# Second mixture of experts of a graph network: rows gathered by token lists made on chip, in place of a scatter of rows into expert tiles

**Profile.** The page is one execution under the profiler, slowest core; times in us unless marked ns, Lnnn a source line. Parts: engine busy times, 40 slices in busy tenths (PEclk is TensorE's granted clock), DMA queues, the critical chain, the costliest instruction groups (busy, mean ns, idle before and its releaser), DMA issues. The chain is left out here.

```text
span 2362.7 us, 32751 instructions
## 1 busy us (share of the span) xinstructions
PE 1822.1 (77%) x10540; PEld 1320.8 (56%) x10541; DVE 950.0 (40%) x2186; ACT 483.1 (20%) x1112; POOL 346.5 (15%) x426
## 2 busy tenths in 40 slices
PE   1698999968887670799911999999999644199991
PEld 1498999967887560466610444555444343066661
DVE  5656899956663241244332000100000354044444
ACT  1202888851110210121102000000000110022220
POOL 2101333310000005011110000000000005522220
PEclk9656999978999765899965999999999855599996
DMA  3101444430113402433156553444655042222226
GB/s 70 55 0 32 137 137 140 139 97 1 47 37 90 74 1 62 133 103 107 53 138 178 145 151 106 110 124 107 180 145 149 16 147 55 64 57 58 58 55 163
DMA packets 138502, 219.73 MB, mean 93 GB/s; under 512 B 40838, under 2 KB 113736, under 8 KB 138082
## 3 DMA queue, kind: packets, MB, share of 16 engines
q1 hardware_dynamic: 100990, 179.83, 28.0%
q0 software_dynamic: 32208, 33.02, 5.1%
q10 hardware_dynamic: 5212, 5.67, 0.8%
HBM read 139.98 MB, written 81.43 MB: 94 GB/s over the span
## 5 line engine op out<-in xcount | busy, mean ns | idle before, releaser
L1924 PE MATMUL bank_w<-strips_w,room_w 125*128 125x500 f32 (+1 forms) x700 | 266.1, 541 | 69.1 <-POOL strips_w L1812 67.1
L1924 PE MATMUL bank_w<-strips_w,later_w 125*128 125x500 f32 (+1 forms) x700 | 264.1, 538 | 3.1 <-DVE aggT_w L1985 1.6
L1924 PEld LDWEIGHTS bank_w<-strips_w,room_w 125*128 125x128 f32 x700 | 127.1, 191 | 210.4 <-issue 210.1
L1924 PEld LDWEIGHTS bank_w<-strips_w,later_w 125*128 125x128 f32 x700 | 126.0, 190 | 141.6 <-issue 139.7
L708 DVE TENSOR_TENSOR hot_b<-hot_b,marks 125x1512 bf16<-125x1512 bf16 (+1 forms) x175 | 150.9, 862 | 23.1 <-DVE hot_b L701 0.6
L801 PE MATMUL p_cw<-hot_b 125*125 125x252 bf16 x625 | 151.7, 278 | 7.3 <-DVE hot_b L708 1.9
L804 PE MATMUL p_cw<-hot_b 125*125 125x126 bf16 x1250 | 150.7, 220 | 0.0
L804 PEld LDWEIGHTS p_cw<-hot_b 125*125 125x125 bf16 x1250 | 145.4, 138 | 0.0
L737 POOL COPY degs_now<-marks 125x16 bf16 (+3 forms) x175 | 91.8, 525 | 332.1 <-PE p_cw L804 191.6
L1005 PE MATMUL p_agg<-xparts,counts 125*125 125x192 bf16 x1250 | 112.2, 252 | 14.1 <-PEq L63 14.1
L2337 PE MATMUL p_up_v<-w_all,xT_v 128*125 x232 | 113.9, 614 | 6.6 <-issue 4.3
(11 more groups left out here) (401 smaller groups left out, 2806.1 us busy)
## 6 DMA issues: line engine op xcount, KB each, us to landing
strips_w<-weights_dram SPq DMA_DIRECT2D x50, 875.0 KB
strips_w<-weights_dram SPq DMA_DIRECT2D x50, 492.2 KB
weights_dram<-h SPq DMA_DIRECT2D x100, 218.8 KB
w_f<-in_L_ffn_w_dram SPq DMA_DIRECT2D x16, 1024.0 KB
weights_dram<-h SPq DMA_DIRECT2D x75, 164.1 KB
w_all<-in_L_ffn_W_dram SPq DMA_DIRECT2D x16, 512.0 KB
rows_v<-placed_dram SPq DMA_DIRECT2D x58, 112.4 KB
y_u<-results_dram SPq DMA_DIRECT2D x10, 560.0 KB
```

The costliest lines, as they stand in the source:

```text
L1924: mm = nc.tensor.matmul(bank[2 * c + f][:, 0:k * P], rows[:, s, f * 128:(f + 1) * 128], strips[:, n % RING, lo:lo + k * P], start=(s == 0) ...
```

**Timings so far.**

| what | before |
|---|---|
| profiled execution, its own time | 2364.67 us |
| its span | 2362.7 us |
| busy: TensorE / VectorE / ScalarE / GpSimd | 1822.1 / 950.0 / 483.1 / 346.5 us |
| head of `second_gnn`, 1215 to 1235 us: moved by DMA | 265 GB/s |
| the same, 1235 to 1255 us / 1255 to 1287 us | 303 / 184 GB/s |
| results of the experts, first scatter / last scatter of 58 | 2070.18 / 2315.63 us |
| experts from 2150 to 2250 us: TensorE busy, granted clock | 97.17 us of 100, 1.00 |
| `combine_second`, first load | 2321.83 us |

**Computes.**

```
logits = xn @ Wr + br                       # 3125 x 8
top_vals, top_idx = jax.lax.top_k(logits, 2)
w = jax.nn.softmax(top_vals, axis=-1)
...
for e in range(8):
    h = gelu(xn @ W1[e] + b1[e])            # 256 -> 512
    y_e = h @ W2[e] + b2[e]                 # 512 -> 256
    y = y + y_e * w_full[..., e, None]
x = x + y
```

**Modification.** The clear of `placed2` at the head of `second_gnn` and the scatter of rows in `route_second` are gone, and so is `placed2`. `route_second` writes the normalised rows to DRAM (`xn`, 10 DMAs of SyncE) and makes, for each of the 58 tiles, the list of its tokens: VectorE splits each place into tile and lane, builds one-hot matrices of both in bfloat16 (in the room of `xT`, which is free by then), and 50 accumulating matmuls give, for every place, row and tile of its token; seven small operations make two index tables of it, `row_at` and `out_at`. In `second_experts` GpSimd gathers the rows of a tile by `row_at` with one indirect DMA (four buffers) and scatters the results by `out_at` (three buffers), the loops over tiles are written out, and `b2` of the tile's expert is added as the result leaves PSUM. The weighted bias of `route_second` is gone; `b2` is loaded to all partitions instead.

```diff
@@ second_gnn
             def _(pool):
-                clear_rows(nc, pool, zero, g.placed2.rearrange("n d -> (n d)"), cleared, clear_out)
                 for o, (i, chunks) in enumerate(ORDER):
...
@@ route_second, SyncE
-                sp.dma_start(b2[:], g.L1_ffn_b2).then_inc(small_in, 16)
+                sp.dma_start(g.b2_all[:], g.L1_ffn_b2[None, :, :].to_broadcast([P, NE, D])).then_inc(small_in, 16)
...
+                for m in range(T // 5):
+                    now = slice(m * 5, (m + 1) * 5)
+                    sp.wait_ge(rows_done, T + 5 * (m + 1))
+                    move(sp, g.xn.rearrange("(t p) d -> p t d", p=P)[:, now, :], xn[:, now, :], xn_out)
+                sp.wait_ge(xn_out, T // 5 * 32)
@@ route_second, GpSimd
-                for k in range(2):
-                    pool.wait_ge(places_ready, k + 1)
-                    if k:
-                        pool.wait_ge(scattered, 16 * T)
-                    nc.gpsimd.tensor_copy(rows[:, :, D], target[:, k, :]).then_inc(target_set, 1)
-                    pool.wait_ge(target_set, k + 1)
-                    for t in range(T):
-                        pool.indirect_dma_start(
-                            out=g.placed2, out_offset=bass.IndirectOffsetOnAxis(ap=place_at[:, k, t:t + 1], axis=0),
-                            in_=rows[:, t, :], in_offset=None, bounds_check=bound, oob_is_err=False).then_inc(scattered, 16)
-                pool.wait_ge(scattered, 2 * 16 * T)
@@ route_second, TensorE
+                pe.wait_ge(marked, 1)
+                for n in range(2 * T):
+                    mm = nc.tensor.matmul(bank[0][0:P, 0:2 * NT], lane_hot[:, n, 0:P], tile_hot[:, :, n, :],
+                                          start=(n == 0), stop=(n == 2 * T - 1))
+                mm.then_inc(listed, 1)
@@ route_second, VectorE
+                step(V.tensor_scalar(part[:], place[:], 1.0 / P, -(P // 2) / P, ALU.mult, ALU.add))
+                step(V.tensor_scalar_add(rest[:], part[:], ROUND))
+                step(V.tensor_scalar_add(part[:], rest[:], -ROUND))
+                step(V.scalar_tensor_tensor(out=rest[:], in0=part[:], scalar=float(-P), in1=place[:], op0=ALU.mult,
+                                            op1=ALU.add))
+                flat = lambda v: v[:].rearrange("p k t -> p (k t)")[:, :, None].to_broadcast([P, 2 * T, 2])
+                step(V.tensor_copy(tile[:], flat(part)))
+                step(V.tensor_scalar_add(lane[:], flat(rest), 1.0))
...
+                step(V.tensor_tensor(hot_of(0), wide(tile, NT),
+                                     pairs(number16[:]).to_broadcast([P, 2 * T, NT // 2, 2]), ALU.is_equal))
+                step(V.tensor_tensor(hot_of(1), hot_of(0), wide(which, NT), ALU.mult))
+                step(V.tensor_scalar(tile_hot[:, 0], tile_hot[:, 0], row_no[:, 0:1], None, ALU.mult))
+                V.tensor_tensor(lane_hot.rearrange("p n (h z) -> p n h z", z=2), wide(lane, C),
+                                pairs(g.iota[:P, 0:C]).to_broadcast([P, 2 * T, C // 2, 2]), ALU.is_equal).then_inc(marked, 1)
...
+                dve.wait_ge(listed, 1)
+                step(V.tensor_copy(free[:], bank[0][0:P, NT:2 * NT]))
...
+                step(V.tensor_scalar_max(g.row_at[:], second[:], 0.0))
@@ second_experts, GpSimd (ROWS, OUT = 4, 3)
+                def gather(i):
+                    if i >= ROWS:
+                        pool.wait_ge(x_turned, i - ROWS + 1)
+                    pool.indirect_dma_start(
+                        out=rows[:, i % ROWS, :], out_offset=None, in_=g.xn,
+                        in_offset=bass.IndirectOffsetOnAxis(ap=g.row_at[:, i:i + 1], axis=0), bounds_check=last_row,
+                        oob_is_err=False).then_inc(rows_in[i % ROWS], 16)
...
+                for i in range(ROWS):
+                    gather(i)
+                for i in range(NT):
+                    scatter(i)
+                    if i + ROWS < NT:
+                        gather(i + ROWS)
...
@@ second_experts, VectorE
+                def take_y(i):
+                    e = owner(dve, i)
+                    dve.wait_ge(down_done, i + 1)
+                    if i >= OUT:
+                        dve.wait_ge(y_out[i % OUT], 16 * (i // OUT))
+                    V.tensor_tensor(y[:, i % OUT, :], p_y[i % 2][0:P, 0:D],
+                                    g.b2_all[:, bass.ds(e, 1), :].rearrange("p a o -> p (a o)"), ALU.add).then_inc(y_ready, 1)
```

More of the change, by code:

```diff
@@ L2078, in route_second @@
         ps = lambda n: ctx.enter_context(nc.psum_tensor(unique(n), [128, 512], F32))
-        rows, xT = sb("rows_z", [P, T, D + 1], F32), sb("xT_z", [128, F, N], F32)
-        xn = rows[:, :, 0:D]
-        place_at, target = sb("place_at", [P, 2, T], U32), sb("target", [P, 2, T], F32)
+        xn, xT = sb("xn_z", [P, T, D], F32), sb("xT_z", [128, F, N], F32)
+        C = P + 1
+        marks = xT[0:P].rearrange("p f n -> p (f n)").bitcast(BF16)
+        lane_hot = marks[:, 0:2 * T * C].rearrange("p (n e) -> p n e", e=C)
+        tile_hot = marks[:, 2 * T * C:2 * T * (C + 2 * NT)].rearrange("p (k n i) -> p k n i", k=2, i=NT)
+        lane, tile = sb("lane_z", [P, 2 * T, 2], BF16), sb("tile_z", [P, 2 * T, 2], BF16)
+        which, number16 = sb("which_z", [P, 2 * T, 2], BF16), sb("number16_z", [P, NT], BF16)
+        row_no, free = sb("row_no_z", [P, 1], F32), sb("free_z", [P, NT], F32)
+        token, second = sb("token_z", [P, NT], F32), sb("second_z", [P, NT], F32)
+        part, rest = sb("part_z", [P, 2, T], F32), sb("rest_z", [P, 2, T], F32)
         stats, small = sb("stats_z", [P, T, 6], F32), sb("small_z", [P, 4, T], F32)
@@ L2239, in _ @@
                     step(V.tensor_tensor(totals[:, 0], hot[:, k], a[:], ALU.mult))
-                    step(V.tensor_reduce(place[:], totals[:, 0], AX.X, ALU.add))
-                    step(V.tensor_copy(place_at[:, k, :], place[:]))
-                    dve.sem_inc(places_ready)
+                    step(V.tensor_reduce(place[:, k, :], totals[:, 0], AX.X, ALU.add))
+                step(V.tensor_scalar(part[:], place[:], 1.0 / P, -(P // 2) / P, ALU.mult, ALU.add))
[6 more added lines that the diff above has]
+                step(V.tensor_scalar_add(lane[:], flat(rest), 1.0))
+                wide = lambda v, n: v[:, :, None, :].to_broadcast([P, 2 * T, n // 2, 2])
+                pairs = lambda v: v.rearrange("p (h z) -> p h z", z=2)[:, None]
+                hot_of = lambda k: tile_hot[:, k].rearrange("p n (h z) -> p n h z", z=2)
+                step(V.tensor_tensor(hot_of(0), wide(tile, NT),
[4 more added lines that the diff above has]
+                                pairs(g.iota[:P, 0:C]).to_broadcast([P, 2 * T, C // 2, 2]), ALU.is_equal).then_inc(marked, 1)
                 step(V.tensor_tensor(past[:], number[:, :, None].to_broadcast([P, NT, NE - 1]),
@@ L2253, in _ @@
                 step(V.tensor_tensor(g.shares[:, 1, :], ratio[:], g.shares[:, 0, :], ALU.mult))
[L2254 to L2265, removed]
+                dve.wait_ge(listed, 1)
+                step(V.tensor_copy(free[:], bank[0][0:P, NT:2 * NT]))
+                step(V.scalar_tensor_tensor(out=token[:], in0=free[:], scalar=float(P), in1=bank[0][0:P, 0:NT],
+                                            op0=ALU.mult, op1=ALU.add))
+                step(V.tensor_scalar(free[:], token[:], 0.0, PAST + 1, ALU.is_equal, ALU.mult))
+                step(V.tensor_scalar(second[:], token[:], float(N), -float(N), ALU.is_gt, ALU.mult))
+                step(V.scalar_tensor_tensor(out=g.out_at[:], in0=token[:], scalar=-1.0, in1=free[:], op0=ALU.add,
+                                            op1=ALU.add))
+                step(V.scalar_tensor_tensor(out=second[:], in0=token[:], scalar=-1.0, in1=second[:], op0=ALU.add,
+                                            op1=ALU.add))
+                step(V.tensor_scalar_max(g.row_at[:], second[:], 0.0))
 def second_experts(nc, g):
     M2 = F2 // 128
+    ROWS, OUT = 4, 3
     with stage(nc) as (ctx, sem):
@@ L2273, in second_experts @@
         ps = lambda n: [ctx.enter_context(nc.psum_tensor(unique(f"{n}{k}"), [128, 512], F32)) for k in range(2)]
[L2274 to L2277, removed]
+        rows, xT = sb("rows_v", [P, ROWS, D], F32), sb("xT_v", [128, 2, F, P], F32)
+        hidden = sb("hidden_v", [P, 2, F2], F32)
+        hidT, y = sb("hidT_v", [128, 2, M2, P], F32), sb("y_v", [P, OUT, D], F32)
         b1_rows, b1 = sb("b1_rows_v", [NE * M2, 128], F32), sb("b1_v", [128, NE, M2], F32)
         p_x, p_up, p_h, p_y = ps("p_x_v"), ps("p_up_v"), ps("p_h_v"), ps("p_y_v")
[L2280 to L2290, removed]
+        b1_in, b1_turned, b1_ready = sem("b1_in_v"), sem("b1_turned_v"), sem("b1_ready_v")
+        rows_in, y_out = [sem(f"rows_in_v{k}") for k in range(ROWS)], [sem(f"y_out_v{k}") for k in range(OUT)]
+        up_read, h_turned = sem("up_read_v"), sem("h_turned_v")
+        x_turned, x_ready, up_done, h_ready = sem("x_turned_v"), sem("x_ready_v"), sem("up_done_v"), sem("h_ready_v")
```

(133 more changed lines are left out.)

78 lines of the change are left out of this document (16 added, 62 removed).

**Outcome.** New time over old: 0.9594, so faster.

The kernel after takes 2270.92 us (median of four runs, 2269.18 to 2276.41) against 2369.74 us before, a ratio of 0.9594 (95% interval 0.9571 to 0.9616): 98.8 us less. The profiled execution took 2276.41 us with a span of 2274.3 us; it is the slowest of the four, while the profiled execution of before (2364.67 us) was faster than the four behind 2369.74 us, so the two traces differ by only 88.4 us.

| stretch, us | before | after | difference |
|---|---|---|---|
| up to the first instruction of `second_gnn` on VectorE | 1211.6 | 1216.3 | +4.6 |
| from there to the first large matmul | 76.1 | 29.1 | -47.1 |
| to the first load of `route_second` | 608.0 | 611.1 | +3.1 |
| to the places of the first choice | 70.6 | 82.3 | +11.7 |
| to the first turned tile of the experts | 90.7 | 25.0 | -65.6 |

A forecast was written before the change was run, and what follows sets the result against it. TensorE was taken to stand still at the second graph network's head and in routing, and to be the limit in the experts. 2370 - 34 - 55 + 4 = 2285 us, experts counted zero; range 2264 to 2306 us.

The forecast's parts named there:

- The clear, forecast as 34 us off: Head of the second graph network: without the 7.5 MB clear the first matmul starts near 1250 us instead of 1288; 34 us off.
- to lay 6 MB ahead of the first matmul: Head of the second graph network: some 6 MB take 25 to 30 us from 1212 us, then normalisation 7 to 10 us.
- Routing, forecast as 55 us off: From the places to the first turned tile: 91 us, mostly the scatter's issues, become 30 to 40 us; 55 us off.
- The broadcast of b2, forecast as 4 us: Routing stage: the 1 MB broadcast of b2 delays the normalisation by some 4 us.
- The experts, forecast as zero with 10 us either way: Experts, 4.31 us a tile, TensorE 97% busy: gathers come just about when needed; zero change, 10 us either way.
- The slower rival of the prediction: Experts: gathers land late, say 12 us after issue, four buffers set above 6 us a tile; near 2400 us; slower 0.03.
- the prediction's few tenths for the loop written out: Experts: the loop over tiles, written out, might lose a few tenths of a us a tile.

**Why the prediction was right, and where it was off.**

The prediction was 2285 us in a range of 2264 to 2306; 2270.92 us was measured. The main cause is that two stretches in which TensorE stood still are gone: 47.1 us at the head of the second graph network, where a buffer was cleared, and 65.6 us between the places and the first tile of the experts, where rows were scattered. Each was shown by putting it back alone: with the clear the kernel took 2318.63 us, with the scatter 2336.57 us.

- **The clear, forecast as 34 us off.** The mechanism was right: the clear cost a wait of GpSimd and, more than that, traffic. With the clear put back and its wait moved to the end of GpSimd's work, the first large matmul still came 73.3 us after the stage's start (29.1 without the clear), since the loads of the old results were late. The Trainium skill (DMA: Bandwidth & Descriptors, "Issuing engines are not separate DMA queues") says that transfers issued from different engines share the same 16 DMA engines; the trace agrees, with the engines 0.99 busy and SyncE's loads late behind GpSimd's clear. The term was too small: it measured 47.1 us. The step that failed was to lay 6 MB ahead of the first matmul and to let normalisation begin when they had landed, which put the first matmul at 1250 us in place of 1288; 4 us more went when the 38 us that this gave were taken as 34. Without the clear VectorE added the old results with no wait at all, from 1225.5 to 1239.6 us, its own work set the pace, and the first matmul came 5.8 us behind it.
- **The 3.1 us more behind it are no part of the change.** From the first large matmul to the routing stage the kernel after took 611.1 us in its profile, the kernel before 608.0. In ten profiles of kernels with the same code there, the kernel after among them, eight took 607.7 to 608.1 us and two 610.9 and 611.1. These two were granted a lower clock: 0.50, the lower of TensorE's two levels, in the first 5 us and about 0.9 in the next 5, where the eight had 0.64 to 0.70 and 1.00, and 0.66 in the 5 us behind a wait of 2.0 us, where the eight had 1.00.
- **Routing, forecast as 55 us off.** Right in kind; 65.6 us measured. I allowed 30 to 40 us for what comes in place of the scatter, and it took 25.0: the four one-hot operations 7.8 us together, where I had set 8.5 and at half the speed 17, the 50 matmuls 5.6 us, where I had set 7 to 10, and the first gather with its landing 4.4.
- **The bias.** The prediction priced only the broadcast that it brings. It left out what the old way would have cost: with the scatter gone the old bias lies on the path, and with it put back the stretch from the places to the first tile grew by 22.5 us. Since the broadcast of 1 MB went with it, the places came 12.9 us earlier, and the whole kernel took 2276.49 us, 5.6 us more, which is not clear of the spread of the runs. In the kernel before this work ended at 1998.5 us, while the scatter issued until 2048.8 us, so its move would have gained nothing there; it is part of what the scatter's removal is worth.
- **The broadcast of b2, forecast as 4 us, cost 11.7.** The prediction gives no working for the 4 us; 1 MB at the 265 GB/s of the head of the second graph network would be 3.9 us. It took 17.3 us from issue to use, 60 GB/s. Not waited for, it cost nothing that was seen (2258.41 us, 12.5 us less, with the places 69.8 us after the stage's first load, before the change 70.6); split at partition 112, it took 9.3 us and the kernel 2261.76 us.
- **The experts, forecast as zero with 10 us either way: 4.7 us longer.** The size came out by luck: two effects nearly cancelled. The prediction let the gathers come just about when they are needed. They came late, which cost 18.8 us: with the gather issued ahead of the scatter the kernel took 2250.06 us and the experts 250.7 us in place of 269.5. And those 250.7 us are 14.1 fewer than before the change. The pace of the kernel after is a loop of result, scatter, gather, transpose and down product that spans two tiles with four buffers, 8.75 us. With three buffers it spans one and the kernel took 2589.89 us; with six (2252.62 us), or with the gather issued first, it is off the path and a tile takes TensorE's own 4.09 us. The slower rival of the prediction was thus near, one buffer away, and would have come not from slow landings (4.2 us, not 12) but from the order of work on two engines. Why the tiles of the kernel before came 4.31 us apart and not 4.09 stays open: the prediction's few tenths for the loop written out are of that size, but the written-out loop was not tried alone, and the change also takes four small operations a tile off VectorE.

Term by term the forecast was -34, -55, +4 and 0, which is -85 us; the traces show -47.1, -65.6, +11.7 and +4.7, which is -96.3. The remaining 2.5 of the 98.8 us are within the spread of single runs. The terms missed by 13, 11, 8 and 5 us, in both directions, so part of the nearness of the sum is luck.

**What to carry to other kernels.**

When a clear or a scatter ahead of a stage goes away, look at what it held back besides its own wait: the loads that shared its DMA engines, and work that was free only in its shadow. For a ring of buffers that a gather fills, follow the loop through every engine's order, not only through the buffers: here one buffer, or the exchange of two lines, decided between 10.0, 4.4 and 4.1 us a tile. And put no wait for a load in front of work that does not use it: done for the broadcast and for the small loads, and with the exchange of the two lines, that gave 38 us more.

**What the runs showed of the hardware that was not expected.**

- A 1 MB broadcast from 8 rows of DRAM to 125 partitions took 17.3 us from issue to use, and 9.3 us when cut into 112 and 13 partitions. The Trainium skill (DMA: Bandwidth & Descriptors, "Why a DMA increments its semaphore by 16 and not by 1") says that a DMA runs on the largest number of engines up to 16 that divides the slowest dimension of its source and of its destination; worked out from that, as an estimate, 125 partitions give 5 engines and 112 give 16. The two times agree in direction; no run here counts the engines, and no other cut was tried.
- A gather of 125 rows of 1 KB landed 4.2 us (median) after its issue, a scatter of the same size 3.8 us, although GpSimd shows only 1.2 to 1.3 us of each. In the loop of three buffers the gather's landing counts in full (issue at 2102.47 us, transpose at 2106.74); of the scatter only the time on GpSimd does, 1.5 us from its start to the gather's, as nothing in the loop waits for it to land.
- The same code ran with two different granted clocks: behind a wait of TensorE of 2.0 us the clock was 0.66 for 5 us in two profiles of ten and 1.00 in the others, and with the lower clock at the start of the stretch this made 3 us of a stretch of 608.
